# Destinations carried beside the gathered rows, and a new place for the maxima products behind a projection

### What is the reference?

```python
def reference(x, ...):
    # attention: scores of every head over 1024 keys, plus bias[dist], softmax, values
    x = x + _layernorm(_L0_attn_ref(_layernorm(x), ...))
    x = x + _layernorm(_L0_ffn_ref(_layernorm(x), ...))

def _L0_ffn_ref(x, router_w, rg, ru, rd, sg, su, sd):
    ...
    xn = xf * rsqrt(mean(xf * xf) + eps)
    probs = softmax(xn @ router_w.T)
    topk_p, topk_i = top_k(probs, 2)
    ...
    xg = xf[dispatch]                      # up to 640 rows for each of 8 experts
    gate = silu(einsum('ech,ehi->eci', xg, rg))
    up = einsum('ech,ehi->eci', xg, ru)
    eout = einsum('eci,eih->ech', gate * up, rd)
    routed = zeros.at[dispatch].add(eout * (w * valid))
    shared = silu(x @ sg) * (x @ su) @ sd
    return shared + routed
```

### What does the change do?

A row of `xg_dram` is 132 numbers wide instead of 128, and number 128 is its destination, as a float. The rows' tile `xfw` has the same pitch, and `xf` is its first 128 columns. For each of the two choices GpSimd writes the destinations beside the rows and scatters the rows with them; the first choice's eight scatters have to land before the second's destinations are written. The scatters into `dst_dram` and its load are gone. VectorE takes an expert's destinations out of its loaded rows, and a load that reuses the rows' buffer waits for that. In `paced`, a maxima product that follows a projection is placed as if the projection had cost 4, and what is left of the cost is charged behind the product.

```diff
-def paced(items, total=None, upto=1.0):
+LATER, BEHIND = ("qk", "ln1", "xT"), 4
+
+
+def paced(items, total=None):
 
     places, end = place_times()
-    total = total or sum(COST[use[0]] for use in items)
-    out, cost, k = [], 0.0, 0
-    for use in items:
-        while k < len(places) - 1 and places[k][0] < cost / total * end * upto:
+    total = total or cost_of(items)
+    out, cost, k, owed = [], 0.0, 0, 0
+    for use, after in zip(items, items[1:] + [("",)]):
+        while k < len(places) - 1 and places[k][0] < cost / total * end:
             k += 1
         out.append((places[k][1], *use))
-        cost += COST[use[0]]
+        cost += COST[use[0]] + owed
+        owed = 0
+        if use[0] in LATER and after[0] == "max":
+            owed = COST[use[0]] - BEHIND
+            cost -= owed
...
-        xg_dram = nc.dram_tensor("xg_dram", (SLOTS, D), F32).ap()
-        dst_dram = nc.dram_tensor("dst_dram", (SLOTS, 1), U32).ap()
+        xg_dram = nc.dram_tensor("xg_dram", (SLOTS, DW), F32).ap()
...
-        xf = sb("xf", [P, T, D])
+        xfw = sb("xfw", [P, T, DW])
+        xf = xfw[:, :, 0:D]
...
-        xg = K1f[:, 0:2 * CAP].rearrange("p (a s d) -> p a s d", a=2, s=ST)
-        xgT = K1[:, :, :].rearrange("p h n -> p (h n)")[:, 4 * CAP:8 * CAP].rearrange("p (a k s) -> p a k s", a=2, k=2)
+        XG = 2 * ST * DW
+        xg = K1f[:, 0:XG].rearrange("p (a s d) -> p a s d", a=2, s=ST)
+        xgT = K1[:, :, :].rearrange("p h n -> p (h n)")[:, 2 * XG:2 * XG + 4 * CAP].rearrange("p (a k s) -> p a k s", a=2, k=2)
...
-            for c in range(SLOTS * D // P // N):
-                sp.dma_start(rows_of[:, c * N:(c + 1) * N], xf[:].rearrange("p t d -> p (t d)")).then_inc(s_xgz, 16)
+            for c in range(SLOTS // P // T):
+                sp.dma_start(rows_of[:, c * T * DW:(c + 1) * T * DW], xfw[:].rearrange("p t d -> p (t d)")).then_inc(s_xgz, 16)
...
-            sp.wait_ge(s_dst, SCAT * B)
-            sp.dma_start(dst_of[:].rearrange("p (e s) -> p e s", e=E),
-                         dst_dram.rearrange("(e p s) a -> p e (s a)", e=E, p=P)).then_inc(s_dstl, 16)
             with sp.Fori(0, E // 2 - 1) as i:
                 for par in range(2):
                     sp.wait_ge(s_eT, 2 * i + par + 1)
+                    hold(sp, s_spass)
+                    sp.wait_ge(s_dstl, 2 * i + par + 1)
                     hold(sp, s_spass)
                     load_rows(2 * i + 2 + par, par)
...
-            c.then(pl.memset(xf[:].rearrange("p t d -> p (t d)"), 0.0))
-            c.then(pl.memset(dst_of[:], 1 << 20))
+            c.then(pl.memset(xfw[:].rearrange("p t d -> p (t d)"), 0.0))
+            c.then(pl.memset(xfw[:, :, D:D + 1], float(1 << 20)))
...
-                for t in range(T):
-                    for k in range(2):
+                for k in range(2):
+                    own = dstf[:, k, bass.ds(b * T, T)]
+                    pl.tensor_tensor(xfw[:, :, D], own, ones32[:, 0:T], ALU.mult).then_inc(s_mark, 1)
+                    pool.wait_ge(s_mark, 2 * b + k + 1)
+                    hold(pool, s_ppass)
+                    for t in range(T):
                         pl.indirect_dma_start(
                             out=xg_dram, out_offset=bass.IndirectOffsetOnAxis(ap=slot[:, t, k:k + 1], axis=0),
-                            in_=xf[:, t, :], in_offset=None, bounds_check=SLOTS - 1,
+                            in_=xfw[:, t, :], in_offset=None, bounds_check=SLOTS - 1,
                             oob_is_err=False).then_inc(s_scat, 16)
-                for t in range(T):
-                    for k in range(2):
-                        pl.indirect_dma_start(
-                            out=dst_dram, out_offset=bass.IndirectOffsetOnAxis(ap=slot[:, t, k:k + 1], axis=0),
-                            in_=mine[:, k, t:t + 1], in_offset=None, bounds_check=SLOTS - 1,
-                            oob_is_err=False).then_inc(s_dst, 16)
-                pool.wait_ge(s_dst, SCAT * (b + 1))
-                hold(pool, s_ppass)
+                    if k == 0:
+                        pool.wait_ge(s_scat, SCAT * b + SCAT // 2)
+                        hold(pool, s_ppass)
                 pool.wait_ge(s_scat, SCAT * (b + 1))
                 pool.sem_inc(s_xfree, 1)
...
-            pool.wait_ge(s_dstl, 16)
             for e in range(E):
+                pool.wait_ge(s_dstl, e + 1)
...
-                    last = tr(psM[:, s * P:(s + 1) * P], xg[:, par, s, :], ident[:])
+                    last = tr(psM[:, s * P:(s + 1) * P], xg[:, par, s, 0:D], ident[:])
...
-                ch.then(v.tensor_scalar(slot[:].rearrange("p t k -> p k t"), flat[:], DROPPED, None, ALU.add))
-                v.tensor_copy(mine[:], dst[:, :, bass.ds(tb * T, T)]).then_inc(s_slot, 1)
+                v.tensor_scalar(slot[:].rearrange("p t k -> p k t"), flat[:], DROPPED, None, ALU.add).then_inc(s_slot, 1)
...
+            v.tensor_copy(dstf[:], dst[:]).then_inc(s_dstf, 1)
...
+                v.tensor_scalar(dst_of[:, bass.ds(e * ST, ST)], xg[:, par, :, D], 0.0, None, ALU.add).then_inc(s_dstl, 1)
```

More of the change, by code:

```diff
@@ L47 @@
 N_GROUPS = B * HG
+DW = D + 4
 XG_ZERO = 16 * (SLOTS * D // P // N)
@@ L394, in sandwich_kernel @@
         dst = sb("dst", [P, 2, B * T], U32)
-        mine = sb("mine", [P, 2, T], U32)
+        dstf = sb("dstf", [P, 2, B * T])
         dst_of = sb("dst_of", [P, E * ST], U32)
@@ L536, in sandwich_kernel @@
         s_ec = sem("expert_out_copied")
-        s_dstz = sem("destinations_cleared")
-        s_dst = sem("destinations_scattered")
-        s_dstl = sem("destinations_loaded")
+        s_dstf = sem("destinations_numbered")
+        s_mark = sem("destinations_beside_rows")
+        s_dstl = sem("destinations_of_expert_ready")
         s_yz = sem("token_rows_zeroed")
@@ L631, in _ @@
             rows_of = xg_dram.rearrange("(p r) d -> p (r d)", p=P)
-            for c in range(SLOTS * D // P // N):
-                sp.dma_start(rows_of[:, c * N:(c + 1) * N], xf[:].rearrange("p t d -> p (t d)")).then_inc(s_xgz, 16)
-            sp.dma_start(dst_dram.rearrange("(p c) a -> p (c a)", p=P), dst_of[:]).then_inc(s_dstz, 16)
+            for c in range(SLOTS // P // T):
+                sp.dma_start(rows_of[:, c * T * DW:(c + 1) * T * DW], xfw[:].rearrange("p t d -> p (t d)")).then_inc(s_xgz, 16)
             max_rows(0, 0, AT_FIRST, FIRST, 0, 0)
@@ L646, in _ @@
                 for c in range((b - 2) * 4, (b - 1) * 4):
-                    sp.dma_start(rows_of_y[:, c * N:(c + 1) * N], xf[:].rearrange("p t d -> p (t d)")).then_inc(s_yz, 16)
+                    sp.dma_start(rows_of_y[:, c * N:(c + 1) * N].rearrange("p (t d) -> p t d", t=T), xf).then_inc(s_yz, 16)
             max_rows(1, 0, AT_0, SIDE_0, 0, 1)
@@ L802, in _ @@
             pool.wait_ge(s_late, E + 4)
-            pool.wait_ge(s_dstz, 16)
             pool.wait_ge(s_xgz, XG_ZERO)
@@ L862, in first @@
                 power(B + 3 * b + 1)
-                standardise(rows, xf[:], 4 * b + 2)
+                standardise(rows, xf, 4 * b + 2)
                 pool.sem_inc(s_xf, 1)
@@ L867, in _ @@
             first(AT_2, SIDE_EVEN, 0)
+            pool.wait_ge(s_dstf, 1)
             with pool.Fori(0, B - 2) as i:
@@ L1734, in in_turn @@
                 while k < len(items) - 1:
-                    if items[k][1][0] in ("qk", "ln1", "xT") and items[k + 1][1][0] == "max":
+                    if items[k][1][0] in LATER and items[k + 1][1][0] == "max":
                         items[k], items[k + 1] = items[k + 1], items[k]
@@ L1938 @@
 SCAT = 16 * 2 * T
+assert SLOTS % (P * T) == 0
 Y_TILES = 2 * B * N * D // P // N
@@ L1953 @@
 TOK_B = 1 + 2 * T + 1 + 2
-TOK_STEPS = TOK_A + TOK_B + T + 1 + 2 + 1 + 3 + 3
+TOK_STEPS = TOK_A + TOK_B + T + 1 + 2 + 1 + 3 + 2
 END_AT = dict(otr=(0, 1), aT=(0, 3), y=(0, 5), ln_y=(0, 6), ln_x1=(0, 8), ln_xf=(0, 11), xT=(0, 12), lg=(0, 15), pos=(1, 2))
```

### What does the profiler show before the change?

One profiled execution on the slowest core, in us unless ns is written; L12 is line 12 of the kernel. 1 busy time (PEld: TensorE's weight loads), 2 busy tenths in 40 slices (PEclk: granted clock), 3 DMA queues, 4 the chain that ended last, 5 costly groups with the idle time before them and its releaser, 6 DMA issues.

```text
span 1015.4 us, 17696 instructions
## 1 busy us (share of the span) xinstructions
PE 858.2 (85%) x6273; PEld 420.0 (41%) x6273; DVE 734.0 (72%) x1697; ACT 551.2 (54%) x800; POOL 320.3 (32%) x322
## 2 busy tenths in 40 slices
PE   3668889899889987688899978899988978999774
PEld 1123334334434433343343434244355656775443
DVE  8987986676687676468767856886069847886896
ACT  5834446555555553355366445555764646777651
POOL 8300101001321056132023723201741663433674
PEclk9779999999999999799999999999998989999998
DMA  5310530020030021003000300300030015310611
GB/s 169 100 67 1 169 126 1 1 63 2 1 84 1 2 75 32 1 1 79 9 1 19 74 1 1 82 3 4 12 63 1 11 28 151 125 56 27 177 32 42
DMA packets 48810, 48.02 MB, mean 47 GB/s; under 512 B 8809, under 2 KB 36336, under 8 KB 48730
## 3 DMA queue, kind: packets, MB, share of 16 engines
q1 hardware_dynamic: 43354, 42.27, 15.3%
q0 software_dynamic: 5376, 4.70, 1.5%
HBM read 20.66 MB, written 15.87 MB: 36 GB/s over the span
## 4 chain that ended last, share of the span: by engine, by line
PE 55%; DVE 23%; issue 10%; DMA 5%; POOL 3%; ACT 3%; SPq 1%; DVEq 0%; POOLq 0%; ACTq 0%
PE psX L1284 11%; PE psX L1236 10%; PE psS L1310 8%; PE psS L1311 8%; DVE mxh L1628 4%; DVE KL L1619 3%; DVE Q L1619 3%; DVE probs L1779 2%; PE psS L1359 2%; DVE V L1788 2%; PE psS L1313 2%; PE psS L1360 2%; DVE bst L1493 2%; PE psS L1361 2%; DMA m_dram<-mrow 1%
## 5 line engine op out<-in xcount | busy, mean ns | idle before, releaser
L1628 DVE TENSOR_REDUCE mxh<-psX 128x1 f32<-128x512 f32 x496 | 323.3, 686 | 149.6 <-PE psX L1239 68.8
L985 ACT ACTIVATE probs<-psS 128x1024 f32<-128x1024 f32 x256 | 260.8, 1024 | 266.2 <-PE psS L1313 181.2
L1236 PE MATMUL psX<-K,Q 128*128 128x512 f16 x496 | 184.2, 391 | 50.3 <-DVE KL L1619 20.0
L1310 PE MATMUL psS<-Q,K 128*128 128x512 f16 x512 | 195.6, 382 | 20.0 <-DMA Q<-m_dram 15.1
L1311 PE MATMUL psS<-Q,K 128*128 128x512 f16 x512 | 195.4, 382 | 0.0
L1284 PE MATMUL psX<-probs,V 128*32 128x512 f32 x1024 | 137.2, 608 | 0.1
L1236 PEld LDWEIGHTS psX<-K,Q 128*128 128x128 f16 x496 | 46.5, 98 | 168.6 <-issue 72.1
L827 POOL DMA_INDIRECT xg_dram<-xf,slot x64 | 63.7, 996 | 148.2 <-DVE mine L1727 98.9
L735 POOL TENSOR_TENSOR rstd<-vare,mhalf 128x8 f32<-128x8 f32 (+1 forms) x24 | 34.8, 1452 | 210.7 <-DVE vare L1505 193.8
L1313 PEld LDWEIGHTS psS<-devS,both_of 128*128 128x128 f16 x576 | 56.7, 99 | 70.2 <-issue 3.6
L816 POOL MEMSET Q<- 1x2048 f16 x12 | 21.6, 1798 | 200.6 <-PE psX L1207 200.3
(11 more groups left out here) (236 smaller groups left out, 1643.5 us busy)
## 6 DMA issues: line engine op xcount, KB each, us to landing
xs<-in_L_attn_x_dram SPq DMA_DIRECT2D x8, 512.0 KB, 4.6
Q<-Q SPq DMA_DIRECT2D x16, 256.0 KB
K<-K SPq DMA_DIRECT2D x16, 256.0 KB
K<-KL SPq DMA_DIRECT2D x16, 256.0 KB
y_dram<-xf SPq DMA_DIRECT2D x8, 512.0 KB, 6.3
xg_dram<-xf SPq DMA_DIRECT2D x5, 512.0 KB, 5.5
K<-xg_dram SPq DMA_DIRECT2D x8, 320.0 KB, 3.4
Q<-in_L_ffn_rg_dram SPq DMA_DIRECT2D x8, 256.0 KB
```

The source lines that it names most:

```text
L985: nc.scalar.activation(probs[:, u % 8, :], psS[u % 2][:], ACT.Exp, scale=SCALE).then_inc(s_exp, 1)
L1236: last = mm(dst, Q1[:, hd, qt * P:(qt + 1) * P], K1[:, hd, h * HALF:(h + 1) * HALF], start=True, stop=not pieces)
L1310: mm(o, K1[:, hd, kt], Q1[:, hd, cols], start=True, stop=False)
L1628: v.tensor_reduce(mxh[:, a, g * TH + qt % TH, h:h + 1], src, AX_X, ALU.max).then_inc(free, 1)
```

### What were the times without the change?

| | |
|---|---|
| median of 3 runs | 1019.54 us (1016.82 to 1020.43) |
| profiled execution | 1017.15 us, span 1015.4 us |
| TensorE matmul busy | 858.2 us (85%) |
| VectorE busy | 734.0 us (72%) |
| ScalarE busy | 551.2 us (54%) |
| GpSimd busy | 320.3 us (32%) |
| row scatters into `xg_dram` | 64, 996 ns each, 63.7 us in all |
| destination scatters into `dst_dram` | 64, 987 ns each, 63.2 us in all |
| GpSimd idle between two scatters | 0.30 us |

### What did the forecast say?

TensorE, 85% busy, was taken to bound most of the time, with gaps waiting for VectorE's banks and the maxima's DRAM return. 1019.5 - 15 - 2 - 7 = 995.5, so 996 us, range 984 to 1010.

### What happened to the run time?

Faster: a run takes 4.7% less time than it did.

The changed kernel takes 970.49 us in the median of 4 runs (969.92 to 972.23), against 1019.71 us before in 4 runs: a ratio of 0.9525, 95% interval 0.9503 to 0.9547.

What follows compares the result with a forecast made beforehand.

Steps and rivals of the forecast that it cites:

- The collision with the maxima: In two attention stretches, dropping 4-byte scatters saves 13 us of waiting and 2 us at half clock, then 2 us.
- The new places: Behind projections, VectorE takes maxima at once and frees the bank sooner; about a fifth of the waits back, 7 us.
- The end of the kernel: Experts' first rows come about 4 us later, but 3.3 us of idle TensorE before 849 us mostly goes; net nothing.
- The strongest way to the slower side: Maxima products behind some 50 projections wait for a bank, 0.5 us each, 25 us: about 1027 us; slower 0.05.

### Why the prediction had the direction right and the size at half

The main cause of the measured outcome is double. About half of the 49 us is the new place of the maxima products: with only the old places put back, the changed kernel takes 997.15 us instead of 970.49, so they are worth 26.7 us. The other half is the removal of 4-byte scatters that held up the row maxima on their way through DRAM. The old places with all the rest of the change are 22.0 us faster than the kernel before (997.15 against 1019.14), and 26.7 and 22.0 make 48.7. By the traces of these two kernels, which have the same places, the two collisions were 23.5 us, and the kernel without them lost 4 us at its end.

**The collision with the maxima, forecast at 15 us for the first and 2 us for the second: right in its mechanism, and in the size of the first, short for the second.** With the same places, the stretch of the kernel with the first collision became 15.9 us shorter and that with the second 7.5 us. The step that failed for the second was to price it by the 1.4 us that the list of waits names for the transfer. The chain of the kernel before showed more: the write issued at 579.33 us was followed by its return only at 588.32 us, 9 us later, where 1.4 us are usual. The list put most of TensorE's idle time then down to a wait for VectorE of 4.4 us, and the matmuls behind it ran in part at half clock (mean granted clock 0.72 from 588 to 594 us). That scatters of 4-byte elements were the cause, and not scatters of any size, was shown with the changed kernel and 16 more scatters for each of the first three sequences: with 4-byte elements it takes 999.83 us, with 528-byte rows 965.74 us. By the Trainium skill, DMA: Bandwidth & Descriptors, "Specifications", a transfer below 512 bytes is done as a read, a change and a write back. The two runs agree in direction, since only the small size was slow, but no run here shows what the DMA engines did inside, nor a size between 4 and 528 bytes, nor small elements that do not lie side by side.

**The new places, forecast at 7 us: the step that was mis-sized.** The forecast named the right mechanism, that VectorE can take a maxima tile at once and then free the projection's bank sooner, but took a fifth of the 34.5 us that TensorE was listed as waiting for the splits of projections. The measured worth is 26.7 us, within 24 to 29 us by the spread of the runs with the old places. The listed waits fell by 22.0 us, to 12.5: nearly two thirds. At most six of the 73 to 103 side uses in a full group stand in new places, each moved ahead by one or two. But those were the ones at which VectorE, with a finished projection in its bank, stood idle for up to 2.5 us because the product that it was to reduce first had not been asked for. In one such case it idled 2.48 us before and 0.95 after, and TensorE's stop of 1.53 us behind it vanished.

**The cost of VectorE's own order was not seen at all.** The forecast took it as given that VectorE takes the maxima tile ahead of the projection. With the old places and VectorE in TensorE's order the kernel takes 951.35 us, 45.8 us less than with the old places and the maxima tile taken first, and 19 us less than the changed kernel. Taking the tile first avoids a wait for ScalarE's copy and makes a longer one for TensorE: in TensorE's order the first kind rose from 13.2 to 36.7 us and the second fell from 117.9 to 45.0 us. The change softened a wait that this order had made. The trace of before had it in plain sight: 134 us of VectorE's idle time ended with a maxima product (68.8 and 65.2 us), though some 10 us of it belong to the first collision. A busy share of 72% does not show that VectorE's order holds TensorE up.

**The end of the kernel, forecast as even: 6.2 us worse.** The rows for the experts were to come 4 us later; they came 5.2 us later. GpSimd has to see eight scatters landed (3.55 us) and mark the rows (0.63 and 0.88 us) before the second eight. The first of these took only 1.34 us in four other kernels with the same code there, so some 2 us of the 5.2 are not the new order by itself. The 3.3 us of idle TensorE behind the weight loads were to go; from the load of the rows to VectorE's last sum the kernel took 3.0 us less. What the sum did not have is 4.0 us between that last sum and the end, 7.1 us instead of 3.1: the DRAIN that closes GpSimd's program took 8.57 us instead of 4.64, and why stays open.

**The strongest way to the slower side did not happen.** It had each product behind a projection wait for half of a split more, 25 us in all. TensorE's waits for the split of a projection fell instead, and its longest ahead of a product fell from 1.5 to 1.1 us. The bank that the product needs is that of three uses before, and at the places read it was free.

### What carries over to other kernels?

Where one engine reads another's tiles in an order of its own, ask at each swap whether the tile taken first has been asked for when the other is ready; if not, the reader sits on a full buffer, and the writer pays. Try the plain order as well: here it was worth 45.8 us, and mending the places 26.7. Put small fields beside a row that is scattered anyway, rather than scatter them alone, above all where a short transfer that others wait for runs at the same time; and price such a collision by the dates of its issues, not only by the wait that the profile names for it.

### What did the runs show of the hardware that was not expected?

- A run of scatters of 4-byte elements from GpSimd made a 4 KB write and a 2 KB return on SyncE's queue take 10.11 and 13.57 us, where 1.3 us is the median. The return landed at 401.16 us, and the share of busy time of the DMA engines was 0.02 or less from 376 us on: they looked idle while others waited.
- As many scatters of 528-byte rows, into a buffer of their own, moved 132 times the bytes and left the same transfers at 2.2 us or less.
- Scatters are issued every 1.27 us (0.97 us and 0.30 us between them) whether an element has 4 or 528 bytes.
- With nothing left to compute, three kernels end 7.0 to 7.1 us behind VectorE's last sum and the three with extra scatters, like the kernel before, 3.1 to 3.2 us. The difference is GpSimd's closing DRAIN, 8.57 us in the three and 4.64 to 4.65 in the others, after 104 scatters from GpSimd in the three and 152 or 168 in the others. What makes it longer stays open.
